# Splitting the odd token row off four table copies in a one-core language-model kernel

## The chip, the cores and the metric

The kernel runs on one core of one Trainium2 chip. The metric is device time in microseconds (us), the median of several executions; before the change it is 1704.46 us (median of 3 runs, 1701.95 to 1710.28).

## The reference, cut to what matters

For 16 sequences of 512 token ids the reference adds, for each position, four rows of a token table, one for each of the last four tokens; then a small four-layer tower with a long convolution is added, and then a dense layer with low-rank updates:

```python
x = _contexts(idx, vocab=1024, order=4)          # the last four tokens of each position
Wt = W.T.reshape(4, 1025, 1024)                  # 1025 rows for each of the four positions
logits = b
for k in range(4):
    logits = logits + Wt[k][x[..., k]]
h = logits
h = h + attn(layernorm(h))     # Win 1024->128, 4 layers (long convolution, 128->512->128), Wout 128->1024
h = h + ffn(layernorm(h))      # dense 1024->1024 plus 16 low-rank updates
```

The token table has 4 x 1025 = 4100 rows of 1024 float32 values, 4 KB each. The row with index 1024 of each of the four parts is the one for "no token yet". That row is why a quarter of the table has 1025 rows and not 1024.

## The kernel before, in words

A tile is 128 positions. Two sequences (8 tiles) are one round. Rounds run from 0 to 8, and each has 8 steps `k`. In round p the tower (a convolution part and a feed-forward part for each of four layers, alternating between the two sequences) runs for round p, while the final dense layer (the `FO` matmuls at L933 to L935) runs on the tiles of round p-1, one tile a step, and GpSimd gathers token rows for tiles of round p+1 into a ring of 16 tiles, `G`. Round 0 also prepares the weights: it multiplies the token table by `Win` (`ptab`, 128 columns), finds scales, and folds the low-rank updates into the dense weight.

A gather (L440) is an indirect DMA issued by GpSimd that adds one row for each of the 128 positions onto a tile of `G`. There are three kinds. `tokens` adds rows of `tok_wt` (1024 columns), `projected` adds rows of `ptab` (128 columns), and `whole` adds rows of a combined table (1152 columns), which holds a token row and its projected row side by side. The combined table is in two halves, `comb_lo` for the parts q = 0 and 1, and `comb_hi` for q = 2 and 3. It is built by DMA: its first 1024 columns are copied from `tok_wt`, HBM to HBM, by the function `copy_rows(q, n)` on the SP queue. `PIECES = [8, 8, 4, 4]` gives the number of pieces for each part; the last piece of each part also takes the odd row, so it has 257 rows for q = 2 and 3, and 129 rows for q = 0 and 1.

What sets the order: the eight pieces of `comb_hi` (`COPY_HIGH`) are issued one after the other in round 0, right behind the load of `lora_a` (`la`). The sixteen pieces of `comb_lo` are issued one in each step of rounds 1 and 2 (`COPY_LOW`), each when the step's `e_h2` has come, which the DVE addition at L1344 signals. The last pieces of q = 0 and q = 1 thus fall in the steps k = 7 of rounds 1 and 2. Each copy adds 16 to a semaphore of its part, `s_cw[q]`. A `whole` gather waits on GpSimd (L473) until all pieces of both parts of its half are there. From tile 16 on `whole` is used for q = 2 and 3, and from tile 32 on for all four. The gather lists `GATHERS` are written by hand for each step.

GpSimd also computes the reciprocal square roots of the layer norms (`rstd`, L494 and L496): `rs_c` for the convolution part, `rs_f` for the feed-forward part. DVE computes the mean and variance (`mv_c`, L1200) and needs `rs_c` for its normalisation (L1205), which TensorE then turns (L757). GpSimd runs its list strictly in order. A wait in a gather therefore also holds back the next `rstd`.

Of the kernel before, what the change touches and what calls it, by code (L numbers as in the profile page):

```python
# [16 lines left out]
VOCAB, DIM, DFF, DEPTH = 1024, 128, 512, 4  # L17
# [8 lines left out]
HALF = ROWS // 2  # L26
# [47 lines left out]
PIECES = [8, 8, 4, 4]  # L74
# [5 lines left out]
def program(nc, idx, tok_wt, tok_w, cols, tok_b, win, bin_, w1t, w2t, woutt, bout, ffn_wt, ffn_bias,  # L80
# [10 lines left out]
    with ctx:  # L91
# [6 lines left out]
        def sem(name):  # L98
            return ctx.enter_context(nc.semaphore(name))
# [101 lines left out]
        s_cw = [sem("comb_rows_copied%d" % q) for q in range(ORDER)]  # L201
# [38 lines left out]
        def after(eng, s, v):  # L240

            if not (isinstance(v, int) and v <= 0):
                eng.wait_ge(s, v)
# [75 lines left out]
        def _(sp):  # L319
# [67 lines left out]
            sp.dma_start(la, lora_a).then_inc(s_lora, 16)  # L387
            def copy_rows(q, n):

                w = VOCAB // PIECES[q]  # L390
                rows = slice((VOCAB + 1) * q + w * n, (VOCAB + 1) * q + (w * n + w if n < PIECES[q] - 1 else VOCAB + 1))
                if q < 2:
                    sp.dma_start(comb_lo[rows, 0:VOCAB], tok_wt[rows, :]).then_inc(s_cw[q], 16)
                else:
                    sp.dma_start(comb_hi[rows.start - HALF:rows.stop - HALF, 0:VOCAB], tok_wt[rows, :]).then_inc(s_cw[q], 16)

            for q, n in COPY_HIGH:
                copy_rows(q, n)

            def body(r):  # L400
                for k in range(r.steps()):
                    if (r.n, k) in COPY_LOW:
                        sp.wait_ge(e_h2, STEPS * (r.p - 1) + k + 1)
                        copy_rows(*COPY_LOW[(r.n, k)])
                    if r.end_late(k) and r.n >= 2:
                        tau = STEPS * (r.p - 1) + k - 2
                        sp.wait_ge(e_out, 2 * tau + 2)
                        sp.dma_start(out[bass.ds(tau * P, P), HV:VOCAB], oh[:, :]).then_inc(s_out_b, 16)
                    if r.end_mm(k) and (r.n >= 2 or k == STEPS - 1):
                        tau = STEPS * (r.p - 1) + k - 1  # L410
                        sp.wait_ge(e_out, 2 * tau + 1)
                        sp.dma_start(out[bass.ds(tau * P, P), 0:HV], h2[(k - 1) % 2][:, 0:HV]).then_inc(s_out[(k - 1) % 2], 16)
# [7 lines left out]
            sp.wait_ge(s_cp[0], 16 * 7)  # L420
            sp.wait_ge(s_cp[1], 16 * 4)
            for q in range(ORDER):
                sp.wait_ge(s_cw[q], 16 * PIECES[q])


        @block.gpsimd
        def _(pool):
# [10 lines left out]
            def gather(dst, table, rows, done):  # L438

                nc.gpsimd.indirect_dma_start(dst, None, table, bass.IndirectOffsetOnAxis(ap=rows.bitcast(u32), axis=0),  # L440
                                             compute_op=ALU.add).then_inc(done, 16)
# [8 lines left out]
            def projected_ahead(t):  # L450

                if t < 2 * STEPS:
                    return 0
                return 32 * (t // STEPS - 2) + (64 if STEPS + t % STEPS in PROJECTED_FIRST else 0)
# [13 lines left out]
            def whole(t, q):  # L468

                if q == 0:  # L470
                    pool.wait_ge(s_fill, t + 1)
                for n in (0, 1) if q < 2 else (2, 3):
                    pool.wait_ge(s_cw[n], 16 * PIECES[n])  # L473
                pool.wait_ge(s_cp[0], 16 * 7)
                pool.wait_ge(s_cp[1], 16 * 4)
                if t < APART:
                    pool.wait_ge(s_gp[t % STEPS], projected_ahead(t) + 32)
                after(pool, s_g[t % STEPS], 64 * (t // STEPS) + 16 * q)
                if q < 2:
                    gather(G[:, t % RING, :], comb_lo, idx_sb[:, t, q:q + 1], s_g[t % STEPS])  # L480
                else:
                    gather(G[:, t % RING, :], comb_hi, idx_hi[:, t, q - 2:q - 1], s_g[t % STEPS])
# [25 lines left out]
            def body(r):  # L508
                p = r.p
                for k in range(STEPS):  # L510
                    def gathers(part):

                        for t, q in r.early_tokens(k, part):
                            tokens(t, q)
                        if r.first and part == T:
                            for q in EARLY_PROJECTED.get(k, []):
                                for t in PROJECTED_FIRST:
                                    projected(t, q)
                        if part == T and r.n in (1, 2):
                            for t, q in r.gathers(k, E):  # L520
                                if q < 2 and 2 * STEPS <= t < APART:
                                    projected(t, q)
                        for t, q in r.gathers(k, part):
                            if t < 2 * STEPS:
                                continue
                            if t < APART and q < 2:
                                tokens(t, q)
                                if part == T:
                                    projected(t, q)
                            else:  # L530
                                whole(t, q)
# [26 lines left out]
                    for t, q in r.gathers_before_root(k):  # L558
                        whole(t, q)
# [1014 lines left out]
```

## Time and profile before

| what | us |
|---|---|
| median of 3 runs | 1704.46 |
| the profiled execution | 1705.83 |
| its span | 1704.0 |
| TensorE busy | 1522.0 (89% of the span) |
| DVE busy | 1340.5 (79%) |
| GpSimd busy | 966.8 (57%) |
| ScalarE busy | 529.1 (31%) |
| queue of GpSimd's gathers (q0) | 147.87 MB, 49.6% of 16 DMA engines |
| queue of SP (q1) | 79.45 MB, 13.0% |
| `comb_hi<-tok_wt` copies | 6 of 1024 KB, 2 of 1028 KB |
| `comb_lo<-tok_wt` copies | 14 of 512 KB, 2 of 516 KB |

Times in the rows are microseconds from the start of the span, unless ns is written. A row of the timeline is the start, the length, the engine, the line, the operation, output <- inputs, how many are merged into it, and in brackets the idle time of the engine ahead of it with what ended that. `SPq` is the SP queue: the length there is how long SP took to issue, not to move the data.

### The profile page before, as it was taken

To read this page: it belongs to the slowest core of one execution; us is meant where nothing else is said; L and a number is where in the kernel's file an instruction comes from. 1 tells how busy PE (TensorE), PEld (TensorE's weight loads), DVE (VectorE), ACT (ScalarE), POOL (GpSimd) and SP (SyncE) were. 2 spreads that over 40 slices of the span, in tenths; PEclk is the share of its full clock that TensorE was granted. 3 is DMA by queue.
4 is the path that set the end of the run, shared out by engine and by line. 5 is a ranking of instruction groups with operands and counts; after the bars stand their busy time and mean duration, and the time that the engine had idled before them with its cause. 6 is when DMAs were issued, how large, how long until landed. Compare 5 with 4: busy or idle time off the path is not lost.

```text
span 1704.0 us, 21349 instructions
## 1 busy us (share of the span) xinstructions
PE 1522.0 (89%) x6963; PEld 786.0 (46%) x6963; DVE 1340.5 (79%) x3224; ACT 529.1 (31%) x714; POOL 966.8 (57%) x989
## 2 busy tenths in 40 slices
PE   3378877877998899899998999999999999999999
PEld 3344443333544455445544554445444554455454
DVE  7545476786888788798889889988998899888443
ACT  3222232242333333233333333333343333222200
POOL 5724476646786778756675667566656664222000
PEclk8689988988999999999999999999999999999999
DMA  9985997536886678847784778476848782000001
GB/s 226 226 282 186 272 265 150 138 76 132 170 165 134 128 159 163 160 96 145 141 154 91 146 138 160 89 155 136 161 86 156 142 154 57 32 25 26 32 38 50
DMA packets 87162, 231.82 MB, mean 136 GB/s; under 512 B 9216, under 2 KB 23816, under 8 KB 86156
## 3 DMA queue, kind: packets, MB, share of 16 engines
q0 software_dynamic: 43776, 147.87, 49.6%
q1 hardware_dynamic: 41548, 79.45, 13.0%
q10 hardware_dynamic: 1728, 3.15, 0.5%
q8 instruction: 56, 0.92, 0.2%
q14 instruction: 54, 0.44, 0.1%
HBM read 192.68 MB, written 54.55 MB: 145 GB/s over the span
## 4 chain that ended last, share of the span: by engine, by line
PE 53%; DVE 13%; POOL 12%; DMA 10%; issue 7%; ACT 3%; another core or an unknown queue 0%; SPq 0%; POOLq 0%; DVEq 0%; ACTq 0%
PE FO L933 9%; PE FO L935 9%; PE FO L934 9%; PE TF L951 8%; POOL G L440 4%; DMA G<-comb_hi,idx_hi 3%; DMA G<-tok_wt,idx_sb 2%; PE FW L757 2%; PE TF L757 2%; PE TC L757 2%; DMA G<-tok_w 2%; PE FO L808 2%; ACT fg L714 2%; POOL conv L556 2%; PE F1a L854 2%
## 5 line engine op out<-in xcount | busy, mean ns | idle before, releaser
L933 PE MATMUL FO<-we,ezT 128*128 128x512 f16 x1024 | 391.2, 382 | 0.0
L934 PE MATMUL FO<-we,ezT 128*128 128x512 f16 x1024 | 390.7, 382 | 0.0
L935 PE MATMUL FO<-we,ezT 128*128 128x512 f16 x1024 | 390.4, 381 | 0.0
L951 PE MATMUL TF<-fg,w 128*128 128x512 f32 x512 | 241.3, 594 | 0.0
L440 POOL DMA_INDIRECT G<-tok_wt,idx_sb x96 | 159.5, 1661 | 63.8 <-DMA G<-tok_wt,idx_sb 42.3
L440 POOL DMA_INDIRECT G<-comb_hi,idx_hi x96 | 154.6, 1610 | 66.3 <-DMA G<-comb_hi,idx_hi 32.2
L660 ACT ACTIVATE conv<-TC,par 128x512 f32<-128x512 f32 x64 | 49.8, 778 | 440.6 <-PE TC L757 440.6
L1370 DVE TENSOR_TENSOR_SCAN conv<-sm,conv 128x512 f32<-128x512 f32 x128 | 174.0, 1399 | 9.8 <-POOL conv L556 9.5
L935 PEld LDWEIGHTS FO<-we,ezT 128*128 128x128 f16 x1024 | 100.8, 98 | 122.7 <-issue 3.3
L714 ACT ACTIVATE fg<-F1a,b1p,sm 128x512 f32<-128x512 f32 x128 | 99.7, 779 | 183.4 <-PE F1a L856 183.0
L934 PEld LDWEIGHTS FO<-we,ezT 128*128 128x128 f16 x1024 | 100.9, 99 | 103.4 <-issue 2.8
L933 PEld LDWEIGHTS FO<-we,ezT 128*128 128x128 f16 x1024 | 100.9, 99 | 101.1 <-issue 3.1
L440 POOL DMA_INDIRECT G<-comb_lo,idx_sb x64 | 111.0, 1734 | 62.8 <-DMA G<-comb_lo,idx_sb 29.5
L757 PE MATMUL TC<-ident,conv 128*128 128x128 f32 x512 | 81.6, 283 | 66.0 <-DVE conv L1205 57.5
L494 POOL TENSOR_TENSOR ve_c<-mv_c,eps_t 128x4 f32<-128x4 f32 x64 | 14.6, 227 | 211.4 <-DVE mv_c L1200 211.1
L951 PEld LDWEIGHTS TF<-fg,w 128*128 128x128 f32 x512 | 94.3, 191 | 73.8 <-issue 61.5
L1357 DVE SCALAR_TENSOR_TENSOR ezT<-FW,ezT 128x1024 f16<-128x1024 f32 x64 | 77.5, 1210 | 62.3 <-ACT ezT L719 62.2
L556 POOL TENSOR_TENSOR conv<-conv,cosT 128x512 f32<-128x512 f32 x64 | 89.5, 1398 | 60.4 <-ACT conv L660 60.4
L714 ACT ACTIVATE fg<-F1b,b1p,sm 128x512 f32<-128x512 f32 x128 | 99.1, 775 | 59.7 <-PE F1b L856 59.6
L757 PEld LDWEIGHTS TC<-ident,conv 128*128 128x128 f32 x512 | 62.7, 144 | 117.4 <-DVE conv L1205 69.5
L494 POOL TENSOR_TENSOR ve_e<-mv_e,eps_t 128x1 f32<-128x1 f32 x64 | 25.0, 390 | 131.3 <-DVE mv_e L1200 129.9
L719 ACT ACTIVATE ezT<-FW 128x1024 f16<-128x1024 f32 x64 | 65.5, 1024 | 109.0 <-PE FW L757 105.0
(234 smaller groups left out, 2962.4 us busy)
## 6 DMA issues: line engine op xcount, KB each, us to landing
out<-AR SPq DMA_DIRECT2D x58, 256.0 KB, 4.8
out<-oh SPq DMA_DIRECT2D x58, 256.0 KB, 5.3
we<-tok_w SPq DMA_DIRECT2D x8, 1024.0 KB, 16.7
G<-tok_w SPq DMA_DIRECT2D x8, 1024.0 KB, 15.8
comb_lo<-tok_wt SPq DMA_DIRECT2D x14, 512.0 KB
comb_hi<-tok_wt SPq DMA_DIRECT2D x6, 1024.0 KB
we<-ffn_wt SPq DMA_DIRECT2D x4, 1024.0 KB, 7.8
comb_hi<-tok_wt SPq DMA_DIRECT2D x2, 1028.0 KB
```

Of the source, the lines that this page charges most:

```text
L440: nc.gpsimd.indirect_dma_start(dst, None, table, bass.IndirectOffsetOnAxis(ap=rows.bitcast(u32), axis=0), compute_op=ALU.add).then_inc(don ...
L556: nc.gpsimd.tensor_tensor(cxc, cx, cosT[:, L, :], ALU.mult).then_inc(c_rot, 1)
L660: nc.scalar.activation(cx, TC[:, :], ACT.Silu, bias=pcol("ln1_b", L), scale=pcol("ln1_w", L)).then_inc(c_x, 1)
L714: nc.scalar.activation(fg[:, c, :], F1[c % 2][:, :], ACT.Silu, bias=b1p[:, FC * Lf + c:FC * Lf + c + 1], scale=wds[:, 1:2]).then_inc(f_g, 1)
L719: nc.scalar.activation(ezT[k % 2][:, 0, :], FW[:, :], ACT.Copy, scale=ZUP).then_inc(e_zh, 1)
L757: last = nc.tensor.transpose(dst[:, P * t:P * t + P], src[:, P * t:P * t + P], ident[:, :])
L933: mm(FO[:, o], zh, we[:, v, 0, o], start=v == 0, stop=False)
L934: mm(FO[:, o], zh, we[:, v, 1, o], start=False, stop=False)
L935: last = mm(FO[:, o], zl, we[:, v, 0, o], start=False, stop=v == VC - 1)
L951: return mm(TF[:, :], w2[:, Lf, c, :], fg[:, c, :], start=c == 0, stop=c == FC - 1)
L1357: V.scalar_tensor_tensor(out=ezT[k % 2][:, 1, :], in0=FW[:, :], scalar=ZUP, in1=ezT[k % 2][:, 0, :], op0=ALU.mult, op1=ALU.subtract).then_ ...
L1370: V.tensor_tensor_scan(dst, rb, src, u0[:, L:L + 1], ALU.mult, ALU.add).then_inc(c_scan, 1)
```

## The change

The last piece of each part becomes two copies: one of 256 (or 128) rows, as all the others have, and one of a single row. The two waits on `s_cw[q]` count one copy more.

```diff
             def copy_rows(q, n):
 
-                w = VOCAB // PIECES[q]
-                rows = slice((VOCAB + 1) * q + w * n, (VOCAB + 1) * q + (w * n + w if n < PIECES[q] - 1 else VOCAB + 1))
-                if q < 2:
-                    sp.dma_start(comb_lo[rows, 0:VOCAB], tok_wt[rows, :]).then_inc(s_cw[q], 16)
-                else:
-                    sp.dma_start(comb_hi[rows.start - HALF:rows.stop - HALF, 0:VOCAB], tok_wt[rows, :]).then_inc(s_cw[q], 16)
+                w, base = VOCAB // PIECES[q], (VOCAB + 1) * q
+                parts = [slice(base + w * n, base + w * n + w)]
+                if n == PIECES[q] - 1:
+                    parts.append(slice(base + VOCAB, base + VOCAB + 1))
+                for rows in parts:
+                    if q < 2:
+                        sp.dma_start(comb_lo[rows, 0:VOCAB], tok_wt[rows, :]).then_inc(s_cw[q], 16)
+                    else:
+                        sp.dma_start(comb_hi[rows.start - HALF:rows.stop - HALF, 0:VOCAB], tok_wt[rows, :]).then_inc(s_cw[q], 16)
...
-                sp.wait_ge(s_cw[q], 16 * PIECES[q])
+                sp.wait_ge(s_cw[q], 16 * (PIECES[q] + 1))
...
-                    pool.wait_ge(s_cw[n], 16 * PIECES[n])
+                    pool.wait_ge(s_cw[n], 16 * (PIECES[n] + 1))
```

## Rows read from the trace of the kernel before

**Rows 1.** Timeline of the SP queue: the eight `comb_hi` copies.

```profile
238.41 1.49 SPq L395 DMA_DIRECT2D comb_hi<-tok_wt  x2
239.95 72.45 SPq L395 DMA_DIRECT2D comb_hi<-tok_wt  x1
...
324.67 3.26 SPq L395 DMA_DIRECT2D comb_hi<-tok_wt  x1
```

**Rows 2.** Busy time by stretch: us, engines (x instructions), PEclk, DMA share, GB/s.

```profile
340.00:360.00 20.00, 11.65 (x46) 5.97 (x46) 18.57 (x33) 10.51 (x15) 4.31 (x8) 0.80 0.06 26
```

**Rows 3.** Timeline of POOL and DVE around 390 us.

```profile
393.02 1.54 POOL L440 DMA_INDIRECT G<-comb_hi,idx_hi  x1 [8.22 <-DMA comb_hi<-tok_wt]
394.00 0.79 POOL L494 TENSOR_TENSOR ve_c<-mv_c,eps_t 128x4 f32<-128x4 f32 x1
...
384.51 0.31 DVE L1200 BATCH_NORM_AGGREGATE mv_c<-st_c 128x2 f32<-128x6 f32 x3
395.95 0.86 DVE L1205 TENSOR_SCALAR conv<-hA,mv_c,rs_c 128x128 f32<-128x128 f32 x3 [9.82 <-POOL rs_c L496]
```

**Rows 4.** Timeline of PE at 397 us, and the stretch behind it.

```profile
397.12 0.48 PE L757 MATMUL TC<-ident,conv 128*128 128x128 f32 x1 [10.27 <-DVE conv L1205]
...
397.00:403.00 6.00, 5.58 (x18) 2.92 (x19) 5.58 (x12) 2.54 (x3) 5.04 (x6) 0.53 0.87 157
```

**Rows 5.** Line L440: two gathers issued at 240.8 and 242.7.

```profile
L440 POOL DMA_INDIRECT G<-tok_wt,idx_sb x2: 1539/1540/1542, 240.8 to 242.7; - x2
...
DMA to landing us min/median/max: 14.8/15.8/16.9
```

**Rows 6.** Line L440: two gathers issued at 274.0 and 275.8.

```profile
L440 POOL DMA_INDIRECT G<-tok_wt,idx_sb x2: 1540/1545/1550, 274.0 to 275.8; - x2
...
DMA to landing us min/median/max: 13.1/14.2/15.2
```

**Rows 7.** Line L440: the one `tok_wt` gather issued at 304.1.

```profile
DMA to landing us min/median/max: 9.0/9.0/9.0
```

**Rows 8.** Line L440: the one `tok_wt` gather issued at 397.4.

```profile
DMA to landing us min/median/max: 6.7/6.7/6.7
```

**Rows 9.** Timeline of POOL and DVE, 300 to 337 us.

```profile
301.08 0.20 POOL L494 TENSOR_TENSOR ve_c<-mv_c,eps_t 128x4 f32<-128x4 f32 x1 [3.16 <-DVE mv_c L1200]
...
326.14 1.54 POOL L440 DMA_INDIRECT G<-ptab,idx_sb  x1 [2.96 <-DMA G<-ptab,idx_sb]
...
336.21 0.34 DVE L1205 TENSOR_SCALAR conv<-hA,mv_c,rs_c 128x128 f32<-128x128 f32 x1 [1.63 <-POOL rs_c L496]
```

**Rows 10.** Timeline of SP, POOL and DVE behind the first 129-row copy.

```profile
508.38 0.76 SPq L393 DMA_DIRECT2D comb_lo<-tok_wt  x1
...
521.67 1.53 POOL L440 DMA_INDIRECT G<-tok_wt,idx_sb  x1 [4.06 <-DMA G<-tok_wt,idx_sb]
...
526.53 1.53 POOL L440 DMA_INDIRECT G<-comb_hi,idx_hi  x1 [1.48 <-issue]
...
531.02 0.60 DVE L1205 TENSOR_SCALAR conv<-hA,mv_c,rs_c 128x128 f32<-128x128 f32 x2 [3.59 <-POOL rs_c L496]
```

**Rows 11.** Line L440: the one `tok_wt` gather issued at 511.1.

```profile
DMA to landing us min/median/max: 10.3/10.3/10.3
```

**Rows 12.** Timeline of POOL and DVE behind the second 129-row copy.

```profile
705.14 1.54 POOL L440 DMA_INDIRECT G<-tok_wt,idx_sb  x1 [4.28 <-DMA G<-tok_wt,idx_sb]
...
714.52 0.60 DVE L1205 TENSOR_SCALAR conv<-hA,mv_c,rs_c 128x128 f32<-128x128 f32 x2 [3.95 <-POOL rs_c L496]
```

**Rows 13.** Timeline of DVE: L1344 in steps 7 and 0, three rounds.

```profile
507.07 1.28 DVE L1344 SCALAR_TENSOR_TENSOR AR<-FW,sm,G 128x1024 f32<-128x1024 f32 x1
...
543.30 1.27 DVE L1344 SCALAR_TENSOR_TENSOR AR<-FW,sm,G 128x1024 f32<-128x1024 f32 x1
...
690.79 1.28 DVE L1344 SCALAR_TENSOR_TENSOR AR<-FW,sm,G 128x1024 f32<-128x1024 f32 x1
...
726.79 1.28 DVE L1344 SCALAR_TENSOR_TENSOR AR<-FW,sm,G 128x1024 f32<-128x1024 f32 x1
...
867.66 1.28 DVE L1344 SCALAR_TENSOR_TENSOR AR<-FW,sm,G 128x1024 f32<-128x1024 f32 x1
...
899.70 1.27 DVE L1344 SCALAR_TENSOR_TENSOR AR<-FW,sm,G 128x1024 f32<-128x1024 f32 x1
```

## The prediction, written before the result
> **What bounds the kernel now.** I began with the page: TensorE is busy for 89% of the span, so over most of it the matmuls set the pace, and a copy from HBM to HBM ought not to matter. Then I read the SP queue's timeline, because the change is only there. Seven of the eight `comb_hi` copies are ordinary, but behind the fourth, the first with 257 rows (the second of the two in the row of 238.41), the next issue hangs for 72.45 us, until 312.40 [rows 1]. The second one with 257 rows is issued at 324.67, and what waits for it goes on only at 393.02 [rows 1, 3]. That is 65 to 73 us for 1 MB. In a stretch when little else is under way, 340 to 360, the DMA engines are busy for 0.06 of 16, one engine's worth, at 26 GB/s [rows 2]. So I read it that a copy of 257 rows runs on one DMA engine alone.
>
> The Trainium skill has the rule behind this, in "DMA: Bandwidth & Descriptors", section "Why a DMA increments its semaphore by 16 and not by 1": a DMA is spread over the largest number up to 16 that divides its slowest dimension. By that rule 257 rows go to 1 engine, 129 rows to 3, and 256 and 128 rows to 16. By that rule, the trace agrees for 257 rows with its 0.06; for 129 rows no row here counts the engines.
>
> Then I asked who waits. GpSimd stands still for 8.22 us until the last `comb_hi` copy has landed, and the `rstd` of the convolution part is queued right behind that gather. DVE had its `mv_c` ready at about 384.9 and then stood idle for 9.82 us, and TensorE for 10.27 us [rows 3, 4]. Here the whole core waits for one DMA engine. The single-engine copy also holds up the gathers, which need all 16 engines: a `tok_wt` gather lands 9.0 us after its issue while it runs and 6.7 us once it is gone [rows 7, 8].
>
> **The change part by part.** I go through it in order of time.
>
> *The 257-row copies become 256 rows on all engines.* One engine now passes 257 rows in 72.45 us beside the gathers, 0.28 us a row. Afterwards each engine has 16 rows of each of the eight pieces, 128 rows, so about 36 us: the copies are through by about 275. If every copy row had to wait for a gather row all the time, the price is the gathers' rhythm: two gathers issued one after the other land 3.9 us apart (240.8 + 14.8 = 255.6, and 242.7 + 16.9 = 259.6) [rows 5], and one has 8 rows on each engine, so 0.49 us a row, 63 us in all, about 300. Both are far ahead of 384.8. The wait of 8.22 us goes whatever the exact figure.
>
> What is late next there? The gather would start 0.3 us (the usual issue gap) after the one ahead of it ended, at 384.8 + 0.3 = 385.1 and not 393.02: 7.9 us earlier. The `ve_c` behind it would start at 386.1, 1.0 us after it as now (394.00 - 393.02); `mv_c` is there at 384.9, so it is not the next bound. **Term 1: 7.9 us.** Its bounds are 6.7 (8.22 less a wait of 1.5, as one issue gap shows [rows 10], should the preceding gather's landing then count) and 8.2.
>
> *TensorE's clock behind that stall.* TensorE idles 10.27 us and the next 6 us are granted a clock of 0.53, so mostly the 1.2 GHz level [rows 4]; they hold 5.58 us of busy matmuls, which at 2.4 GHz would take about 3. Not all of that is on the path, since the turns wait for DVE in between. After the change the idle time is 10.27 - 7.9 = 2.4 us. Between 0 and 2.6 us I take **term 2: 1.0 us**, nearer the lower end because DVE has its own work there.
>
> *The gathers ahead of it.* Around 326 GpSimd waits 2.96 us for a gather that is slowed by the copies then in flight, and after it `rs_c` comes 1.63 us late for DVE [rows 9]. With no copies after 300 at the latest, the wait goes; DVE can win its idle time, no more. **Term 3: 1.6 us**, between 0 and 1.63. It adds to term 1, because the end of that wait (393.02) was set by the copy and not by the work ahead of it.
>
> *Do the copies slow the gathers between 240 and 300?* This is what speaks against the change, since eight pieces now load all engines at once. But the rows say that it makes no difference. At 240.8 to 242.7 three full-width copies and a single-engine one are in flight, and the gathers land 3.9 us apart. At 274.0 to 275.8 only the single-engine copy is, and they land 3.9 us apart again (287.1, 291.0) [rows 5, 6]. A gather is done when its slowest engine is, and one shared engine slows it as much as 16. So I take 0, and there is cover: at 301.08 GpSimd waits 3.16 us for DVE [rows 9].
>
> *The 129-row copies become 128 rows.* The first is issued at 508.38. The gather issued at 511.1 takes 10.3 us to land against 6.7 us undisturbed [rows 8, 10, 11]. GpSimd waits 4.06 us and then 1.48 us, and `rs_c` is 3.59 us late for DVE [rows 10]. The second, in round 2, gives 4.28 us and 3.95 us [rows 12]. With 8 rows on every engine the copy is over in 8 x 0.28 = 2.3 us, or 3.9 us beside a gather; it is issued 2.7 us ahead of that gather, so it is nearly gone. The gather then lands 10.3 - 6.7 = 3.6 us earlier; GpSimd is free at 517.9, 3.8 us earlier than 521.67, so the landing decides. I take 0.4 us off for what is left of the copy: 3.2 us. A second look bounds it: from L1344 of step 7 to L1344 of step 0 it is 36.23 us in round 1, 36.00 in round 2, and 32.04 in round 3, which has no copy [rows 13]. At most 4.2 and 4.0 us can come back; below, 2 us, if the gather list of these rounds (three kinds, more issues) is by then itself the bound. **Term 4: 2 x 3.2 = 6.4 us**, bounds 4 and 8.2; 0 if nothing comes back.
>
> *The four single-row copies.* Each is one more issue on SP, at 0.3 to 0.8 us as the others there (0.76 for a copy) [rows 10]. In round 0 SP has nothing to do from the last copy (327.9) to 352.8; in steps 7 the next store is issued a little later, and nobody waits for it at that point. 4 KB beside 1 MB is nothing for the engines. Cost 0; without that cover, 4 x 0.8 = 3.2 us.
>
> *The sum.* 7.9 + 1.0 + 1.6 + 6.4 = 16.9 us. The profiled execution is 1705.83 us, of which 1704.0 is the span and 1.83 lies around it: it becomes 1688.9. It stands 1.37 us above the median of 1704.46, so on the scale of the medians the forecast is 1687.6. Behind each of these places nothing runs to a fixed time: all that follows is released by what was late, so a gain made there stays.
>
> **The rivals.**
> *A: only the wait at 393 counts.* The steps 7 gain nothing, as TensorE or the list of gathers there ends last anyway. For it: TensorE is 89% busy. Against it: DVE idles 3.59 and 3.95 us for `rs_c` there, and round 3 is 4 us shorter. Time: 1704.46 - 10.5 = 1694.0.
> *B: the change does not do what it says.* The width does not hang on the number of rows, or the single row keeps one engine long. For it: that a row count sets the width is inferred from one stretch. Against it: two of eight pieces are slow, just the two with 257 rows. Time: 1704.5.
> *C: the copies at full width slow the gathers.* Reading and writing HBM from 16 engines at once stretches each gather in the 262 to 300 us stretch, GpSimd falls behind, and its `rstd` with it. Seven `tok_wt` gathers lie there. The gain of 16.9 and the cover of 3.16 are used up at 20.1 / 7 = 2.9 us a gather, so from a rhythm of 6.8 us on it is slower than before. At twice the rhythm now (7.8 us) it costs 27.3 - 3.2 = 24.1, and the time is 1704.5 + 7.2 = 1711.7. Against it: 3.9 us with three full-width copies in flight.
> *D: a copy's whole share of an engine passes between two gather packets.* A piece has 16 rows on an engine, at 4 KB and 26 GB/s 0.16 us each, 2.5 us; five pieces more than now give 12.6 us of delay on GpSimd less 3.2, so 9.4 us lost, and 1697.0. Against it is the same 3.9 us. In the Trainium skill, "DMA: Bandwidth & Descriptors", section "Queues, rings and completion order", an engine goes round its queues a packet at a time and a packet is 9 to 17 descriptors; by that rule D would hold if these rows are packed so, and the trace does not agree as far as rows 5 show.
> *E: more comes back*, as the clock gives all of 2.6 us and the steps 7 give 8.2: 1704.46 - 20.3 = 1684.2.
>
> **How the numbers follow.** The forecast has 0.63, E 0.10, A 0.14, D 0.04, B 0.05, C 0.04. From 1681 (E with some spread of the runs) to 1697 the range holds the forecast, E, A and D. A measurement of this kernel can tell about 0.5%, 8.5 us, from no change. Faster by more than that: the forecast, E, A and nearly half of D, less a share of A that falls short: 0.88. Within it: B, the rest: 0.08. Slower: C, 0.04.
>
> **What would show it.** In the profile after, no SP issue of a `comb_hi` copy should last tens of us, and the last should be out before 300. No wait of GpSimd for `comb_hi<-tok_wt` should remain, and DVE's idle time of 9.82 us ahead of L1205 should be below 3. The `tok_wt` gathers of 304 and 360 should land in about 6.7 us. From L1344 of step 7 to that of step 0 it should be near 33 us in rounds 1 and 2. The forecast is wrong if gathers between 240 and 300 land more than 3.9 us apart, if a new wait of GpSimd for `comb_hi` shows up, or if those steps stay at 36 us.

## The result, and the profile after

The changed kernel takes 1691.15 us, the median of 5 runs (1688.53 to 1694.53), against 1704.46 us before (here the median of 5 runs as well). The ratio is 0.992, with a 95% interval of 0.9904 to 0.9936: a small gain of 0.8%, but clear of the spread of the runs. The forecast was 1687.6 us with a range of 1681 to 1697. The span of the profiled execution fell from 1704.0 to 1689.3 us, by 14.7 us where the sum said 16.9.

The SP queue's timeline after, as in [rows 1]. The columns are start, length of the issue, queue, line, operation, output <- input:

```profile
254.72 5.40 SPq L398 DMA_DIRECT2D comb_hi<-tok_wt  x1
...
260.17 2.80 SPq L398 DMA_DIRECT2D comb_hi<-tok_wt  x1
...
350.59 0.49 SPq L396 DMA_DIRECT2D comb_lo<-tok_wt  x1
```

The reader is to see that no issue hangs for 72 us any more (the longest takes 7.09 us), and that the last `comb_hi` copy (of one row) has been issued by 262.97 and not by 327.93. Issued is not landed; the last copy's line has

```profile
DMA to landing us min/median/max: 29.3/29.3/29.3
```

so it lands at about 289.5, where the second copy of 257 rows had landed at about 393. The last row above is the first `comb_lo` copy. Its issue, 0.49 us now, hung for 19.99 us behind that second copy before (352.80 to 372.79), which the prediction did not look at. The stretch behind, as in [rows 2] (us, engines, PEclk, DMA share, GB/s), has no copy left on one engine:

```profile
340.00:345.00 5.00, 2.91 (x9) 1.60 (x10) 5.00 (x6) 3.11 (x7) 0.00 (x0) 0.50 0.00 0
```

GpSimd and DVE at the place of [rows 3]:

```profile
383.42 1.54 POOL L443 DMA_INDIRECT G<-comb_hi,idx_hi  x1 [0.30 <-issue]
384.40 0.79 POOL L497 TENSOR_TENSOR ve_c<-mv_c,eps_t 128x4 f32<-128x4 f32 x1
...
386.35 0.86 DVE L1208 TENSOR_SCALAR conv<-hA,mv_c,rs_c 128x128 f32<-128x128 f32 x3 [1.90 <-POOL rs_c L499]
```

The 8.22 us wait is gone, only the issue gap of 0.30 is left, and DVE idles 1.90 us instead of 9.82. What is late next is the gather's own place ahead of `rs_c` in GpSimd's list.

And the starts of L1344 (now L1347) in steps 7 and 0 of rounds 1 and 2, as in [rows 13]:

```profile
498.33 1.28 DVE L1347 SCALAR_TENSOR_TENSOR AR<-FW,sm,G 128x1024 f32<-128x1024 f32 x1
...
531.91 1.27 DVE L1347 SCALAR_TENSOR_TENSOR AR<-FW,sm,G 128x1024 f32<-128x1024 f32 x1
...
679.35 1.28 DVE L1347 SCALAR_TENSOR_TENSOR AR<-FW,sm,G 128x1024 f32<-128x1024 f32 x1
...
713.67 1.27 DVE L1347 SCALAR_TENSOR_TENSOR AR<-FW,sm,G 128x1024 f32<-128x1024 f32 x1
```

They are 33.58 and 34.32 us apart, against 36.23 and 36.00 before.

The same line, with one start in each step, makes a good ruler for the whole kernel. I took "before minus after" at each of its 64 starts:

| stretch | before | after | difference |
|---|---|---|---|
| first `comb_hi` issue to L1344 of round 1, step 0 | 114.39 | 112.77 | 1.6 |
| round 1, step 1 to step 2 | 29.03 | 21.60 | 7.4 |
| round 1, step 2 to step 7 | 107.90 | 108.76 | -0.9 |
| round 1, step 7 to round 2, step 0 | 36.23 | 33.58 | 2.65 |
| round 2, step 2 to step 3 | 22.47 | 20.78 | 1.7 |
| round 2, step 5 to step 6 | 20.76 | 22.40 | -1.6 |
| round 2, step 7 to round 3, step 0 | 36.00 | 34.32 | 1.7 |
| from there to L1344's last start | 951.94 | 950.77 | 1.2 |

The other steps agree within 0.05 us. The copies themselves began 0.6 us earlier, which no edit explains. The sum is 14.3, and the last 0.4 us lie behind the last start. Two rows, +1.7 and -1.6, have nothing to do with the copies. In the first, the clock granted to TensorE was 0.92 before and 1.00 after; in the second, DVE waited 1.78 us for a store ahead of its L1347 at 656.54.

### The profile page after: what moved, and what is told of

The parts are those of the page before. It is cut to its first block, busy times and chain, and to the rows that moved or that the text cites. A ratio compares the mean times of both kernels' runs of the same rounds, so it can differ in the third digit from the quotient of the medians.

```text
span 1689.3 us, 21353 instructions
## 1 busy us (share of the span) xinstructions
PE 1518.3 (90%) x6963; PEld 784.4 (46%) x6963; DVE 1341.8 (79%) x3224; ACT 528.6 (31%) x714; POOL 967.4 (57%) x989
## 4 chain that ended last, share of the span: by engine, by line
PE 51%; DVE 16%; DMA 11%; POOL 11%; issue 7%; ACT 4%; SPq 0%; POOLq 0%; DVEq 0%; ACTq 0%
PE TF L954 8%; PE FO L936 8%; PE FO L937 8%; PE FO L938 8%; POOL G L443 4%; DMA G<-comb_hi,idx_hi 3%; DMA G<-tok_wt,idx_sb 2%; PE FW L760 2%; DMA G<-tok_w 2%; PE TF L760 2%; PE TC L760 2%; ACT fg L717 2%; PE F1a L857 2%; POOL rs_c L499 1%; DMA we<-tok_w 1%
```

## The experiments

Each kernel was timed beside the kernel before on the same chip. The gain, in us, is (1 - ratio) times the median of before in that comparison.

| kernel | median | before | ratio (95%) | gain |
|---|---|---|---|---|
| changed kernel, first | 1691.15 | 1704.46 | 0.9920 (0.9904 to 0.9936) | 13.6 |
| upper table only | 1698.54 | 1706.60 | 0.9958 (0.9943 to 0.9972) | 7.2 |
| lower table only | 1697.24 | 1706.60 | 0.9956 (0.9941 to 0.9972) | 7.5 |
| 251 + 6 rows | 1695.35 | 1706.60 | 0.9942 (0.9925 to 0.9960) | 9.9 |
| 127 + 2 rows | 1713.55 | 1706.60 | 1.0045 (1.0027 to 1.0064) | -7.7 |
| before, again | 1707.34 | 1707.31 | 1.0001 (0.9985 to 1.0016) | -0.2 |
| changed kernel, again | 1690.63 | 1707.31 | 0.9908 (0.9889 to 0.9928) | 15.7 |
| lower copies in round 0 | 1692.98 | 1707.31 | 0.9918 (0.9900 to 0.9937) | 14.0 |
| the same, tiles 24 to 31 whole | 1685.50 | 1707.31 | 0.9871 (0.9849 to 0.9892) | 22.0 |
| two copies a step | 1681.92 | 1704.34 | 0.9874 (0.9851 to 0.9897) | 21.5 |
| 252 + 5 and 126 + 3 rows | 1690.67 | 1704.34 | 0.9918 (0.9894 to 0.9941) | 14.0 |

My theory was that the number of rows sets how many engines a copy runs on, and that the gain has two separate parts: the wait near 390 with what leads up to it, and the gathers beside the 129-row copies. The first four kernels part this from its rivals.

### One half of the change at a time

The edit of both (and of the next three kernels) is where the last piece is cut, `CUT[q]` rows from its end, 0 for not at all:

```diff
-                parts = [slice(base + w * n, base + w * n + w)]
-                if n == PIECES[q] - 1:
-                    parts.append(slice(base + VOCAB, base + VOCAB + 1))
+                end = base + w * n + w
+                parts = [slice(base + w * n, end)]
+                if n == PIECES[q] - 1:
+                    cut = CUT[q]       # upper only: [0, 0, 1, 1]; lower only: [1, 1, 0, 0]
+                    parts = [slice(base + w * n, end + 1 - cut)] + ([slice(end + 1 - cut, end + 1)] if cut else [])
```

> Only the two last pieces of the upper table (q = 2, 3) are split into 256 rows and one; the last pieces of the lower table keep 129 rows. Theory (a DMA of 257 rows runs on one engine, one of 129 on few, and both gains are separate): the wait at 393 us goes and with it about 9 us, the steps from k = 7 to k = 0 stay at about 36 us in rounds 1 and 2; 1695 us. Rival 1 (only the wait at 393 counts, and all else between the two kernels is chance of the granted clock): as the changed kernel, 1691 us. Rival 2 (the gain comes from the lower table): 1704 us.

Measured: 7.2 us gained, where the expectation's 1695 us meant 9.5. No wait for a `comb_hi` copy is left, and the steps from 7 to 0 stay at 36.05 and 36.52 us.

> Only the two last pieces of the lower table (q = 0, 1) are split into 128 rows and one; the pieces of 257 rows stay. Theory: the wait at 393 us stays at about 8 us; the steps from k = 7 to k = 0 fall from 36.2 and 36.0 us to 33.6 and 34.3 us; 4 us gained, 1700 us. Rival 1: nothing beyond noise, 1704 us. Rival 2: 1692 us.

Measured: 7.5 us gained, where I expected 4. The steps from 7 to 0 are 33.58 and 32.68 us. But the wait for the unchanged `comb_hi` copy was shorter than in the first profile:

```profile
390.46 1.54 POOL L446 DMA_INDIRECT G<-comb_hi,idx_hi  x1 [2.58 <-DMA comb_hi<-tok_wt]
```

What follows: there are two parts, of about the same size, and they add up: 7.2 + 7.5 = 14.7 against 13.6 and 15.7 for the whole change. The rivals of both expectations fall. What was open then was why the wait near 390 was 2.58 us here and 8.22 us in [rows 3].

### The number of rows, not the number of copies

`CUT = [1, 1, 6, 6]`:

> As the changed kernel, but the 257 rows of q = 2 and 3 are cut into 251 and 6 rows and not into 256 and 1: as many DMAs and bytes, but 251 has no divisor up to 16 beside 1. The lower table is split into 128 and 1. Theory (the number of rows sets the width): the 251 rows run on one engine, SP's issue behind the first hangs for about 70 us, GpSimd waits some 8 us for the copy near 390, and the time is that of the kernel with only the lower table split, about 1700 us. Rival (any cut into two DMAs frees the queue, or the odd row itself is what is slow): as the changed kernel, 1691 us.

Measured: 9.9 us gained, and SP's issue hangs again:

```profile
241.90 72.85 SPq L401 DMA_DIRECT2D comb_hi<-tok_wt  x1
```

The issue of the last 6 rows, behind the second 251, hangs too, until 372.57. In the stretch from 340 to 350 one engine's worth, 0.06, is busy at 26 GB/s, exactly as in [rows 2]:

```profile
340.00:350.00 10.00, 4.54 (x15) 2.38 (x16) 9.96 (x12) 6.12 (x10) 2.49 (x2) 0.50 0.06 26
```

So as many copies and bytes as in the changed kernel, with no odd row in the large one, but 251 rows, behave as 257 did. The wait near 390 was 2.11 us, where I expected some 8. The time is that of the kernel with only the lower table split, within the intervals, and 3.7 to 5.8 us short of the whole change; since its interval just overlaps those of the whole change, it is the profile and not the time that decides here.

`CUT = [3, 3, 5, 5]`:

> As the changed kernel, but 257 rows are cut into 252 and 5, and 129 rows into 126 and 3. Theory (the width is the largest number up to 16 that divides the rows; 252 and 126 give 14): no issue of SP hangs for tens of us, no wait for a comb_hi copy near 390, and the time is the changed kernel's, 13 to 17 us below before. Rival (only multiples of 16 rows are spread, all else goes to one or few engines): as the cut into 251 and 6 for the upper table and 127 and 2 for the lower, 1710 us or more.

Measured: 14.0 us gained, and the ten copies of the upper table are issued in 27.01 us in all (26.46 in the changed kernel):

```profile
235.40 27.01 SPq L401 DMA_DIRECT2D comb_hi<-tok_wt  x10
```

GpSimd does not wait for a `comb_hi` copy, and the steps from 7 to 0 are 33.56 and 33.80 us, as in the changed kernel:

```profile
382.45 1.54 POOL L446 DMA_INDIRECT G<-comb_hi,idx_hi  x1 [0.30 <-issue]
```

252 and 126 are no multiples of 16, but both have the divisor 14. By the time and by these rows the theory holds here too: were only multiples of 16 spread, it would be near the kernel with 127 rows below, some 20 us slower. The Trainium skill, "DMA: Bandwidth & Descriptors", section "Why a DMA increments its semaphore by 16 and not by 1", has the largest divisor up to 16 for this; the runs agree for 251, 252, 256 and 257 rows, as far as one engine and many can be told apart. No run here counts 14.

### 129 rows on still fewer engines

`CUT = [2, 2, 1, 1]`, so 127 rows, a prime number:

> The upper table as in the changed kernel (256 and 1 rows); the 129 rows of q = 0 and 1 are cut into 127 and 2. Theory: 127 rows go to one engine and take 127 x 0.28 = 36 us, so the gathers of that and the next step land 2 to 3 us late each, and the step from k = 7 to k = 0 grows beyond that of 129 rows on three engines, to 37 us or more in rounds 1 and 2: 1695 to 1699 us. Rival 1 (a gather is only slowed once, whatever the length of the copy): the steps as before, 36 us, and 1695 us. Rival 2 (these copies don't matter): 1691 us.

Measured: 7.7 us slower than before, and slower than the theory and both rivals said. The steps from 7 to 0 are 41.04 and 49.47 us, against about 36 with 129 rows. The first grows by 5 us, which the expectation (37 us or more) allowed: GpSimd waits 4.04, 0.86 and 3.08 us ahead of three gathers there, and `rs_c` is 5.71 us late for DVE. The second shows a further cost. The SP queue:

```profile
688.46 15.43 SPq L399 DMA_DIRECT2D comb_lo<-tok_wt  x1
703.94 1.97 SPq L414 DMA_DIRECT2D out<-oh  x1
```

and what DVE waits for:

```profile
727.33 0.75 DVE L1341 SCALAR_TENSOR_TENSOR oh<-FO,sm,AR 128x512 f32<-128x512 f32 x1 [12.35 <-DMA out<-oh]
```

The copy of the last two rows hangs for 15.43 us at its issue behind the 127 rows, the store of `oh` is behind both, and DVE cannot write `oh` until that store has landed: 12.35 us. The store itself is slow as well: it lands 23.3 us after its issue, where the median of these stores is 5.4 us. In round 1 the issue of the two rows hangs just as long (15.95 us), but most stores come from ScalarE's queue there, so there is less behind the copy on SP. Rival 1 falls, as does rival 2: the longer the single-engine copy, the more it costs. It also shows that 129 rows ran on more than one engine: in the kernel before, the store behind them is issued in 0.63 us.

### The same two kernels once more

> The kernel before, unchanged, once more. The halves alone gained 8.1 us (upper table) and 9.4 us (lower table) against 13.3 us together, and the kernel with only the lower table split waited 2.6 us for the copy near 390 where the first profile of before waited 8.2 us. Theory: how long GpSimd waits there differs from execution to execution by some us, as the end of the 65 us copy and the arrival of GpSimd are independent; this profile then shows a wait between 2 and 9 us. Rival: the wait is 8.2 us again in this kernel, and the lower table's split itself shortened it. Time equal to before.

Measured, at the place of [rows 3]:

```profile
388.53 1.54 POOL L440 DMA_INDIRECT G<-comb_hi,idx_hi  x1 [3.75 <-DMA comb_hi<-tok_wt]
...
391.47 0.86 DVE L1205 TENSOR_SCALAR conv<-hA,mv_c,rs_c 128x128 f32<-128x128 f32 x3 [5.35 <-POOL rs_c L496]
```

3.75 us this time. So the wait differs from one execution to the next: 8.22 and 3.75 in two of the same kernel, 2.58 with the lower table split. The two traces of the kernel before say which side moved. GpSimd is free for this gather at 384.8 in both. The second 257-row copy was issued at 324.67 and let the gather go 68.4 us later in the first, and at 322.69 and 65.8 us later in the second. So it is the copy that came 4.5 us sooner; what makes the copy itself vary stays open. The runs of the kernel before lie between 1702.77 and 1712.55 (12 runs), those of the changed kernel between 1689.83 and 1692.43, but these are only 5.

> The changed kernel, unchanged, once more, to have it on the same chip as the others of this call. Steps from k = 7 to k = 0 of 33.6 us and 32.7 to 34.3 us, no wait for a comb_hi copy, and a clock at half level for 3 to 5 us behind the TensorE idle time near 387. 13 to 15 us faster than before. Rival: the first comparison was lucky, 10 us or less.

Measured: 15.7 us gained, steps of 33.39 and 32.64 us, no wait for `comb_hi`. The half clock behind the idle time lasted about 3 us, and 6.6 us in the first profile: see term 2 below.

### What is left of the steps 7, and a faster version

```diff
-COPY_HIGH = [(q, n) for q in (2, 3) for n in range(4)]
-COPY_LOW = {(n, k): (n - 1, k) for n in (1, 2) for k in range(8)}
+COPY_HIGH = [(q, n) for q in (2, 3) for n in range(4)] + [(q, n) for q in (0, 1) for n in range(8)]
+COPY_LOW = {}
```

> The changed kernel with all 16 lower-table pieces issued in round 0 right behind the upper-table ones, and none in rounds 1 and 2. Theory (what is left of the steps k = 7 is the copy beside the gathers, and the DMA engines have room from 300 to 350): the steps from k = 7 to k = 0 fall to about 32 us, some 2 us gained, but the gathers between 300 and 330 land in 9 us and not 6.9, which gives back up to 2 us: 1689 to 1691 us. Rival 1 (the gathers around 310 to 330 set the pace again): slower by 2 to 4 us. Rival 2 (SP's issues or the queue of copies block the load path): not seen, as SP has no other load there.

Measured: 14.0 us gained, no difference from the changed kernel within the interval. The steps from 7 to 0 are 34.01 and 34.17 us though no copy runs there. So I was wrong that a copy is what keeps them above 32 us. And GpSimd waits for landings around 320 again, as in [rows 9]: 2.93 us at 317.42, and

```profile
329.29 1.54 POOL L443 DMA_INDIRECT G<-ptab,idx_sb  x1 [2.63 <-DMA G<-ptab,idx_sb]
```

In the changed kernel, which has no copy in flight there, each of these gathers is issued 0.3 us after the one before. So it is copies beside these gathers that cause that wait, at full width here as on one engine before.

With `APART = 3 * STEPS` added, tiles 24 to 31 need one gather where they had two:

> As the kernel before this one, and the tiles 24 to 31 use the combined lower table for q = 0 and 1 (one gather of 1152 columns in place of a token gather and a projected one), which 16 gathers fewer in round 2. Theory: GpSimd's list in round 2 is 16 x 1.84 us shorter, but it ends only the step k = 7 there; that step goes from about 34 to about 32 us: 1 to 2 us gained over the kernel before this one. Rival (the list of gathers in round 2 is hidden under TensorE throughout): no difference.

Measured: 22.0 us gained, 8 us more than the kernel above, where I expected 1 to 2. The step from 7 to 0 falls to 31.67 us in round 2, and stays at 33.67 in round 1, where the list is the same. The list of gathers was what kept these steps long. It also held others: from step 0 to step 1 of round 2 it is 18.50 us against 19.59, and from step 6 to step 7 it is 20.75 against 22.80. So the list in round 2 was not hidden under TensorE, and the rival falls.

Then the copies were moved out of the stretch around 320 as well:

```diff
+COPY_LOW = {(1, k): [(0, k), (1, k)] + ([(k, 7)] if k < 2 else []) for k in range(7)}
...
-                        copy_rows(*COPY_LOW[(r.n, k)])
+                        for piece in COPY_LOW[(r.n, k)]:
+                            copy_rows(*piece)
```

> The changed kernel with the 16 lower-table pieces issued in round 1 alone, two in each of the steps 0 to 6 (three in steps 0 and 1) and none in step 7 or in round 2, and tiles 24 to 31 gathered from the combined lower table. Theory: the stretch from 300 to 350 us goes back to that of the changed kernel (the 2 to 3 us that issuing all pieces in round 0 lost there come back), the step from k = 7 to k = 0 of round 2 stays at 31.7 us, that of round 1 at 33.5 us because its list of gathers is the same; round 1's other steps stay at 20.75 us as TensorE bounds them: 1682 to 1685 us, faster than the kernel with all pieces in round 0. Rival: two pieces a step slow the gathers or the stores of round 1 so that some of its steps grow by a us or more each: 1690 us.

Measured: 1681.92 us, the lowest median of all, and 6 to 8 us below the changed kernel by the ratios (0.9874 against 0.9908 and 0.9920). From the first `comb_hi` issue to L1344 of round 1, step 0, it is 112.6 us again (115.8 and 118.1 in the two kernels above), and the steps from 7 to 0 are 33.40 and 31.90 us.

Two pieces a step made no step of round 1 longer. By the ratios (0.9874 and 0.9871, on different chips) it is not told apart from the kernel above; by the spans of the two profiles, 1679.9 and 1683.8, it is 3.9 us shorter.

## Why the prediction was right, and where a step of it missed

*One engine.* Right, by 251 against 252 and 256 rows, and by 127 against 126 and 128.

*Term 1, the wait near 390: 7.9 us.* Right in this pair of profiles: 7.4 us, from 29.03 to 21.60. Wrong as a typical value. The four profiles of kernels with a single-engine copy have 29.03, 25.13, 24.19 and 23.56 us for that step, so the whole is worth 2 to 7.5 us; those with the upper table spread have 21.4 to 21.9. I took one profiled execution for the median. The wait is the difference between the copy's landing and GpSimd's arrival, and the landing alone moved by 4.5 us between two executions of one kernel. Such a wait needs a range of its own, and the 6.7 to 8.2 us of the prediction left this out.

*Term 2, TensorE's clock: 1.0 us.* Wrong; it was about 0. The idle time did fall from 10.27 to 2.36 us, and yet the 3.4 us from 389.00, which is 1.5 us after TensorE started again, had half the clock, and the stretch after was not full either:

```profile
389.00:392.40 3.40, 3.40 (x10) 1.66 (x11) 3.13 (x5) 1.83 (x3) 2.89 (x3) 0.50 0.77 122
392.40:396.00 3.60, 3.60 (x13) 1.41 (x12) 3.60 (x5) 0.00 (x0) 2.87 (x3) 0.67 0.83 267
```

In the second profile of the changed kernel, behind an idle time of 2.37 us, the two stretches at the same place had 0.69 and 1.00:

```profile
388.40:391.80 3.40, 3.40 (x14) 1.80 (x15) 3.13 (x6) 2.03 (x3) 2.85 (x3) 0.69 0.87 135
391.80:395.40 3.60, 3.60 (x18) 1.65 (x17) 3.60 (x5) 0.00 (x0) 2.90 (x4) 1.00 0.82 263
```

In finer stretches the granted clock is 0.50 from 388.2 to 394.8 in the first, 6.6 us, and in the second 0.59 and 0.50 from 386.8 to 390.4, about 3 us at half level. In the kernel before it was at 0.50 already from 390 to 397, while TensorE was idle, and of its busy time only about 5 us had the half clock. So a shorter idle time did not mean fewer matmuls at half clock. The next step took 23.65 and 21.84 us in these two, and 22.78 and 21.95 us in the two of before. Their means, 22.7 and 22.4, say that the shorter stall bought nothing from the clock that can be seen beside a spread of 1.8 us.

*Term 3, the gathers around 320: 1.6 us.* Right in mechanism, and right in size in the first pair (1.6 us); over more profiles a little small. From the first copy to L1344 of round 1, step 0, four profiles with the single-engine copies (both of before, the lower table only, 251 + 6) have 114.4, 115.9, 115.8 and 115.6 us. Four with the upper table spread (the changed kernel twice, the upper table only, 127 + 2) have 112.8, 113.2, 112.7 and 113.4. The difference of the means is 2.4 us. The term was capped at DVE's idle time of 1.63; I did not look for what else comes earlier, and what the rest is remains open.

*No loss between 240 and 300.* Nearly right. The gathers there were a little slower: GpSimd waited 7.12 us at 284.03 where it had waited 6.01 us at 283.37. The cover I named took it, as its slack at 300 fell from 3.16 to 1.61 us:

```profile
300.19 0.20 POOL L497 TENSOR_TENSOR ve_c<-mv_c,eps_t 128x4 f32<-128x4 f32 x1 [1.61 <-DVE mv_c L1203]
```

The copies landed by about 289.5: later than the "about 275" of the prediction and earlier than its bound of 300. Until then the gathers issued one after the other landed up to 4.1 us apart (251.3, 255.0, 259.1 and 262.9 for the first four), as in [rows 5]; the 3.9 us that the prediction set as its limit held but for 0.2. Rivals C and D would have needed a slower rhythm, which did not come.

*Term 4, the 129-row copies: 6.4 us.* Right in mechanism; in size too high for the first pair of profiles and too low for the second: 2.65 and 1.68 us, 4.3 in all, in the first, 3.4 and 5.4, 8.9 in all, in the second (36.83 to 33.39 and 38.06 to 32.64), and 7.5 us for the lower table alone in the timed runs. In round 1 the gather behind the copy lands in 7.7 us and not 10.3, and GpSimd's wait of 4.06 us became 1.45, where the prediction had it gone but for some 0.4; DVE's idle time ahead of L1205 fell from 3.59 to 1.17 us. What I had named as the lower bound, the list of gathers of these rounds, is indeed what stays: moving the copies away gained nothing more there, shortening the list did.

*The single-row copies cost 0.* No cost was seen, but none of the runs parts it from the rest, since every kernel that splits rows off issues the small copies as well. In the steps 7 the issue of the single row takes 0.63 and 1.15 us on SP. 252 + 5, with other small copies, takes the same time.

So the total was within the range, 3.6 us above the forecast, with terms that missed in both directions; that they cancel in part was luck. In the first pair of profiles the sum of 16.9 fell short by 0.5 in term 1, 1.9 in term 2 (1.0 expected, -0.9 in steps 2 to 7) and 2.1 in term 4, and got back about 2.3 in places that the copies don't touch. Over all profiles the terms are nearer 4.6 (the mean of the three other than 251 + 6, less 21.5; 4.0 with it), 0, 2.4 and 6.6, which makes 13.6, at the lower end of the 13.6 and 15.7 that the timed runs gave.

## What to carry to other kernels

Look at the number of rows of every DMA, above all where a table has one row more than a round number: splitting a row off had no cost that could be seen here, and the large copy then runs on many engines instead of one or a few. The signs in a profile are an issue on the queue that hangs for tens of us, a DMA share of one in sixteen in a quiet stretch, and gathers that land some 2 us late. And a wait between two independent chains is to be read from several executions before it goes into a sum.

## What the runs showed of the hardware

A copy held by one engine does not only take long itself. It stops the issuing queue behind it: 72.45 us behind 257 rows, 15.43 us behind 127, and a store that has nothing to do with it then comes late, at a price of 12.35 us of DVE's time. The step from 7 to 0 grew by 13.5 us with that store, and by 5 us in round 1, where it was the gathers alone that were late.

A gather is slowed nearly as much by a copy on one engine as by copies on all. Gathers issued one after the other land 3.9 us apart in [rows 5], with copies at full width in flight, and 3.9 us apart in [rows 6], with the single-engine copy alone. In the changed kernel, once the copies have landed, they are 2.5 us apart (292.7 and 295.2). That is why spreading the copies cost next to nothing.

And a stall of TensorE of 2.4 us can cost as much clock afterwards as one of 10.3 us: the step behind it had a granted clock of 0.89 in one execution of the changed kernel and 0.96 in another, against 0.92 behind the stall of 10.3 us.
